# Sliding attention in a 57-place order, with per-expert sums and batch-norm sums taken out of the matmuls and the tail

### What does this kernel compute?

```
routed FFN    h = relu(norm(x) Wi^T + bi)
              twice: h = relu(h + h Ws^T + bs + h Wr[e]^T + br[e])   e = the expert of a 64-token segment
              x += h Wo^T + bo
batch-norm    y = attention(norm(x)) Wl + bl;   x += norm(x) + relu((y - mean(y)) / sqrt(var(y) + eps) * gamma + beta)
attention     mean and var of each of 64 channels over all 16 x 256 tokens
sliding       q (4 heads), k, v = projections; each divided by its root mean square, last 16 of 64 features rotated
attention     softmax over the 16 positions up to the query's; the output rotated back, then a grouped projection; x += it
```

### Which lines change?

In sliding attention `ladder` takes its spacing as an argument, 57 places, and every operation of every engine has a place of its own. The sum of squares, the inverse root (a power on GpSimd) and the scaling are split in a part for keys and values and one for queries; the back rotation is split by half. In the routed FFN the shared weights are added to each segment's expert weights, five chunks by GpSimd in linear attention, one by GpSimd and two by VectorE in the routed FFN; the shared matmuls go, and the first layer's two halves use 64 partitions each. In batch-norm attention a running sum of the lower channels and per-chunk statistics are taken as chunks finish; the upper sum stays at the end; centring and scaling are done by chunk. The core of the diff:

```diff
-            with pool.Fori(1 if N.prepared else 0, ITERS) as it:
-                norm_rstd(nc, pool, S, C, N, it)
+            if not N.prepared:
+                norm_rstd(nc, pool, S, C, N, 0)
+            pool.wait_ge(C.sem("early"), C.count("early"))
+            for c in range(CHUNKS // 2):
+                C.experts.add_shared(pool, nc.gpsimd.tensor_tensor, c)
+                C.experts.add_bias(nc, C, c)
+            norm_rstd(nc, pool, S, C, N, 1)
+            for c in range(CHUNKS // 2, CHUNKS // 2 + 1):
+                C.experts.add_shared(pool, nc.gpsimd.tensor_tensor, c)
+                C.experts.add_bias(nc, C, c)
...
+            nc.vector.tensor_tensor(C.experts.shared[:].rearrange("p (l n) -> p l n", l=2),
+                                    C["rff_shared"].rearrange("p (l n) -> p l n", l=2),
+                                    bcast(C["ident"], 1, 2), ALU.add).then_inc(C.experts.shared_ready, 1)
...
+    def add_shared(self, engine, add, c):
+
+        engine.wait_ge(self.shared_ready, 1)
+        engine.wait_ge(self.loaded[c], 16 * SEGS)
+        w = self.routed[:, c, :, 0:2 * HID]
+        add(w, w, bcast(self.shared[:], 1, SEGS), ALU.add).then_inc(self.added[c], 1)
+
+    def add_bias(self, nc, C, c):
+
+        nc.gpsimd.tensor_tensor(self.bias[:, c], self.routed[:, c, :, 2 * HID:].rearrange("p j l -> p l j"),
+                                bcast(C["rff_bs"], 2, SEGS), ALU.add).then_inc(self.added[c], 1)
...
-            for c in range(CHUNKS):
+            if not N.prepared:
+                norm_rstd(nc, pool, S, C, N, 0)
+            for c in range(CHUNKS // 2 + 1, CHUNKS):
                 pool.wait_ge(C.experts.loaded[c], 16 * SEGS)
-            nc.gpsimd.tensor_tensor(bias[:], routed[:, :, :, 2 * HID:].rearrange("p c j l -> p c l j"),
-                                    C["rff_bs"].unsqueeze(1).unsqueeze(3).broadcast_to([P, CHUNKS, 2, SEGS]), ALU.add)\
-                .then_inc(S["bias"], 1)
-            with pool.Fori(1 if N.prepared else 0, ITERS) as it:
-                norm_rstd(nc, pool, S, C, N, it)
+                C.experts.add_bias(nc, C, c)
+            C.experts.add_shared(pool, nc.gpsimd.tensor_tensor, CHUNKS // 2 + 1)
+            norm_rstd(nc, pool, S, C, N, 1)
...
+            for c in range(CHUNKS // 2 + 2, CHUNKS):
+                C.experts.add_shared(v, nc.vector.tensor_tensor, c)
...
-                        ins = nc.tensor.matmul(PS[w][:, 1, half * T:(half + 1) * T], first[:, half, :], xT[:, w],
-                                               start=True, stop=True)
-                    ins.then_inc(S["hid_ps"], 1)
+                        rows = slice(half * D, (half + 1) * D)
+                        nc.tensor.matmul(PS[w][:, half, 0:T], first[rows, :], xT[rows, w], start=True, stop=True)\
+                            .then_inc(S["hid_ps"], 1)
                 for l in range(2):
                     for w in range(W):
                         pe.wait_ge(S["h0"] if l == 0 else S["h1"], it * W + w + 1)
-                        pe.wait_ge(C.experts.loaded[it * W + w], 16 * SEGS)
-                        nc.tensor.matmul(PS[w][:, l, :], shared[:, l, :], hT[l][:, w], start=True, stop=False)
+                        pe.wait_ge(C.experts.added[it * W + w], 2)
                         for j in range(SEGS):
                             at = slice(j * SEG, (j + 1) * SEG)
                             for m0 in range(0, HID, D):
                                 ins = nc.tensor.matmul(PS[w][m0:m0 + D, l, at],
                                                        routed[:, it * W + w, j, l * HID + m0:l * HID + m0 + D],
-                                                       hT[l][:, w, at], start=False, stop=(j == SEGS - 1))
+                                                       hT[l][:, w, at], start=True, stop=True)
...
+            def channel_sums(it, w):
+                c, of = it * W + w, FT[:, bass.ds(it * (W * T) + w * T, T)]
+                vec.wait_ge(S["FT"], c + 1)
+                nc.vector.bn_stats(halves_of[:, bass.ds(c, 1), :].rearrange("p o k -> p (o k)"), of)\
+                    .then_inc(S["halves"], 1)
+                vec.wait_ge(S["lower_sum"], c + 1)
+                nc.vector.tensor_scalar(junk[lower, bass.ds(it * (W * T) + w * T, T)], of[lower, :], 0.0,
+                                        running[:, bass.ds(c, 1)], ALU.add, ALU.add,
+                                        accum_out=running[:, bass.ds(c + 1, 1)]).then_inc(S["lower_sum"], 1)
...
-            vec.wait_ge(S["FT"], CHUNKS)
-            nc.vector.tensor_scalar(junk[lower, :], FT[lower, :], 0.0, 0.0, ALU.add, ALU.add,
-                                    accum_out=total1[lower, :]).then_inc(S["sum1"], 1)
             vec.wait_ge(S["sum1_ps"], 1)
             nc.vector.tensor_copy(total2[:], PS[0][:, 0, 0:1]).then_inc(S["sum1_moved"], 1)
             vec.wait_ge(S["sum1_moved"], 1)
             nc.vector.tensor_scalar(junk[upper, :], FT[upper, :], 0.0, total2[upper, :], ALU.add, ALU.add,
                                     accum_out=total1[upper, :]).then_inc(S["sum2"], 1)
+            vec.wait_ge(S["halves"], CHUNKS)
+            nc.vector.bn_aggr(both[:], halves_of[:]).then_inc(S["aggregated"], 1)
+            vec.wait_ge(S["spread_ps"], 1)
+            nc.vector.tensor_scalar(gap[:], PS[0][:, 0, 4:5], 0.5, None, ALU.mult).then_inc(S["bn_gap"], 1)
+            nc.vector.tensor_scalar(var[:], PS[0][:, 0, 3:4], 0.5, EPS, ALU.mult, ALU.add).then_inc(S["bn_spread"], 1)
+            nc.vector.tensor_scalar(shift[:], PS[0][:, 0, 2:3], 0.5, None, ALU.mult).then_inc(S["bn_spread"], 1)
+            vec.wait_ge(S["bn_gap"], 1)
+            vec.wait_ge(S["bn_spread"], 2)
+            nc.vector.scalar_tensor_tensor(var[:], gap[:], gap[:], var[:], ALU.mult, ALU.add).then_inc(S["bn_gap"], 1)
             vec.wait_ge(S["sum2_ps"], 1)
             nc.vector.tensor_scalar(mean[:], PS[0][:, 0, 1:2], 1.0 / TOKENS, None, ALU.mult).then_inc(S["bn_mean"], 1)
             vec.wait_ge(S["bn_mean"], 1)
-            nc.vector.tensor_scalar(FT[:], FT[:], mean[:], None, ALU.subtract).then_inc(S["bn_centred"], 1)
-            vec.wait_ge(S["bn_centred"], 1)
-            nc.vector.tensor_tensor_reduce(junk[:], FT[:], FT[:], 1.0, 0.0, ALU.mult, ALU.add, total2[:])\
-                .then_inc(S["bn_squared"], 1)
-            vec.wait_ge(S["var_ps"], 1)
-            nc.vector.tensor_scalar(var[:], PS[0][:, 0, 2:3], 1.0 / TOKENS, EPS, ALU.mult, ALU.add).then_inc(S["bn_var"], 1)
+            nc.vector.tensor_tensor(shift[:], shift[:], mean[:], ALU.subtract).then_inc(S["bn_mean"], 1)
+            vec.wait_ge(S["bn_mean"], 2)
+            vec.wait_ge(S["bn_gap"], 2)
+            nc.vector.scalar_tensor_tensor(var[:], shift[:], shift[:], var[:], ALU.mult, ALU.add).then_inc(S["bn_var"], 1)
             vec.wait_ge(S["bn_rstd"], 1)
             nc.vector.tensor_tensor(gain[:], gain[:], C["bna_gamma"], ALU.mult).then_inc(S["bn_gain"], 1)
+            vec.wait_ge(S["bn_gain"], 1)
+
+            def centre_channels(c):
+                at = slice(c * T, (c + 1) * T)
+                nc.vector.tensor_scalar(FT[:, at], FT[:, at], mean[:], gain[:], ALU.subtract, ALU.mult)\
+                    .then_inc(S["centred"], 1)
+
+            for c in range(W):
+                centre_channels(c)
             vec.wait_ge(S["h_plus_x"], CHUNKS)
             for c in range(CHUNKS):
                 at = slice(c * CW, (c + 1) * CW)
                 vec.wait_ge(S["y_ps"], c + 1)
                 nc.vector.tensor_tensor(H[:, at], H[:, at], PS[c % W][:, 1, 0:CW], ALU.add).then_inc(S["h_new"], 1)
+                if c + W < CHUNKS:
+                    centre_channels(c + W)
...
-def ladder(stages, depth, then=None):
-
-    for n in range(SPACING * (CHUNKS - 1) + depth):
+def ladder(stages, spacing, then=None):
+
+    for n in range(spacing * (CHUNKS - 1) + max(k for k, _ in stages) + 1):
         for k, stage in stages:
-            if n >= k and (n - k) % SPACING == 0 and (n - k) // SPACING < CHUNKS:
-                stage((n - k) // SPACING)
+            if n >= k and (n - k) % spacing == 0 and (n - k) // spacing < CHUNKS:
+                stage((n - k) // spacing)
...
-            def root_mean_squares(c):
+            def root_kv(c):
+                pool.wait_ge(S["kv_ms"], c + 1)
+                nc.gpsimd.tensor_tensor(of_kv(rms[:, c % W]), of_kv(ms[:, c % W]), of_kv(minus_half[:]), ALU.pow)\
+                    .then_inc(S["kv_rms"], 1)
+
+            def root_q(c):
                 pool.wait_ge(S["ms"], c + 1)
-                nc.gpsimd.tensor_tensor(rms[:, c % W], ms[:, c % W], minus_half[:], ALU.pow).then_inc(S["rms"], 1)
+                nc.gpsimd.tensor_tensor(of_q(rms[:, c % W]), of_q(ms[:, c % W]), of_q(minus_half[:]), ALU.pow)\
+                    .then_inc(S["rms"], 1)
...
+            def turn_back(c, half):
+                pool.wait_ge(S["O0"] if half == 0 else S["O1"], c + 1)
```

(122 more changed lines are left out.)

36 lines of the change are left out of this document (9 added, 27 removed).

### What did one profiled run look like?

How to read it: one execution, slowest core, us unless ns; L and a number is a source line. 1 busy time by engine, 2 the same in 40 slices (tenths; PEclk the granted TensorE clock), 3 DMA queues, 4 the chain that set the end, 5 groups by cost and what they waited for, 6 DMA issues and landing times. The chain is left out here.

```text
span 939.1 us, 13121 instructions
## 1 busy us (share of the span) xinstructions
PE 696.9 (74%) x4499; PEld 466.5 (50%) x4499; DVE 517.8 (55%) x1359; ACT 341.9 (36%) x620; POOL 217.1 (23%) x195
## 2 busy tenths in 40 slices
PE   2687667978882699984767777747876978999674
PEld 1565555647661323233656666633322645886453
DVE  0144883444547556752455545327375799444597
ACT  1232112425451245442333332212334967433253
POOL 6421110130201010102344434122013566000320
PEclk9899777988996599995667666555887999999788
DMA  8652221000000100000000000033000000000001
GB/s 278 177 158 76 77 63 59 2 1 1 1 1 0 60 1 1 1 14 22 6 6 6 7 6 6 6 116 138 0 1 31 1 0 1 1 2 1 1 21 26
DMA packets 18988, 32.31 MB, mean 34 GB/s; under 512 B 6482, under 2 KB 15730, under 8 KB 18162
## 3 DMA queue, kind: packets, MB, share of 16 engines
q1 hardware_dynamic: 16370, 22.11, 7.5%
q0 software_dynamic: 2560, 9.44, 3.2%
HBM read 29.54 MB, written 1.05 MB: 33 GB/s over the span
## 5 line engine op out<-in xcount | busy, mean ns | idle before, releaser
L150 POOL TENSOR_TENSOR norm_rstd<-norm_var,minus_half 128x16 f32<-128x16 f32 x16 | 47.1, 2942 | 367.2 <-DVE norm_var L144 367.2
L1184 ACT ACTIVATE m_g<-PS,w_slot 128x512 f32<-128x512 f32 x96 | 60.7, 685 | 72.2 <-PE PS L1237 65.9
L1137 DVE TENSOR_TENSOR m_gw<-m_g,PS 128x512 f32<-128x512 f32 x96 | 61.4, 683 | 41.8 <-PE PS L1245 29.6
L1237 PE MATMUL PS<-m_xT,w_slot 64*128 64x512 f32 x192 | 71.4, 702 | 6.9 <-ACT m_g L1184 6.8
L1261 PE MATMUL PS<-m_gw,w_slot 128*64 128x512 f32 x192 | 57.7, 671 | 0.0
L246 PE MATMUL PS<-w_base,tok_windows 128*128 128x128 f32 x128 | 22.0, 347 | 28.1 <-DMA tok_windows<-in_emb,tok_ids 18.5
L1409 POOL TENSOR_TENSOR win_rms<-win_ms,win_minus_half 128x24 f32<-128x24 f32 x8 | 33.3, 4167 | 37.4 <-DVE win_ms L1467 37.4
L1974 ACT COPY rat_xf<-PS 64x512 f32 x32 | 33.7, 1052 | 5.4 <-PE PS L2030 5.2
L1245 PE MATMUL PS<-m_gT,m_sel 48*128 48x512 bf16 x96 | 24.2, 425 | 15.3 <-DVE m_gw L1137 9.6
L226 POOL DMA_INDIRECT tok_windows<-in_emb,tok_ids x32 | 30.5, 952 | 21.5 <-PE PS L257 9.2
L1696 PE MATMUL PS<-win_v,win_probT 64*128 64x65 f32 x256 | 29.7, 405 | 7.5 <-ACT win_probT L1588 6.5
(11 more groups left out here) (327 smaller groups left out, 1656.8 us busy)
## 6 DMA issues: line engine op xcount, KB each, us to landing
rff_routed<-in_routed SPq DMA_DIRECT2D x64, 129.0 KB, 2.1
rat_hf<-in_rat_den SPq DMA_DIRECT2D x1, 2048.0 KB, 7.6
rat_hf<-in_rat_num SPq DMA_DIRECT2D x1, 2048.0 KB, 13.5
w_slot<-in_w_rat SPq DMA_DIRECT2D x1, 1716.5 KB, 17.0
w_slot<-in_w_win SPq DMA_DIRECT2D x1, 1378.5 KB, 5.9
w_slot<-in_w_m SPq DMA_DIRECT2D x1, 1329.0 KB, 6.1
w_slot<-in_w_early SPq DMA_DIRECT2D x1, 1156.0 KB
out<-H SPq DMA_DIRECT2D x8, 128.0 KB, 2.2
```

What stands on the lines that cost most here:

```text
L150: nc.gpsimd.tensor_tensor(N.rstd[:], N.var[:], C.minus_half[:], ALU.pow).then_inc(S["norm_rstd"], 1)
L1137: nc.vector.tensor_tensor(gw[:, i % 2, half, :], g[:, i % 2, half, :], gate_bank[half], ALU.mult)\
L1184: nc.scalar.activation(g[:, i % 2, half, :], hid_bank[(n - 1) % 3], ACT.Gelu, bias=b1[:, s:s + 1])\
L1237: nc.tensor.matmul(hid_bank[n % 3], w1[lane(half), s, :], pair_of(xT, pair)[lane(half)], start=True, stop=True).then_inc(S["hid_ps"], 1)
```

### How long did it take before?

| | |
|---|---|
| median of 3 runs | 940.95 us (935.21 to 942.48) |
| profiled execution | 940.95 us, span 939.1 us |
| mean granted TensorE clock | 0.813 |
| busy, share of span | PE 74%, PE weight loads 50%, DVE 55%, ACT 36%, POOL 23% |
| linear attention, 80 to 147 us | PE 42.53, DVE 51.04, ACT 9.50, POOL 6.76 us busy |
| routed FFN, 147 to 204 us | PE 51.55, DVE 25.05, ACT 20.98, POOL 6.51 |
| sliding attention, 463 to 595 us | PE 99.12, DVE 69.15, ACT 42.81, POOL 54.39; granted clock 0.67 |

### What was expected?

The prediction took sliding attention's operation order as the bound, with TensorE's work bounding it afterwards. Gains of 31 + 8 + 4 us less 2 us made 41 us, so 900 us, range 878 to 922 us.

### What happened to the run time?

Run time went down by 5.9%.

| | before | after |
|---|---|---|
| median | 940.64 us (935.21 to 942.48, 4 runs) | 884.86 us (881.39 to 886.91, 4 runs) |
| ratio | | 0.9413, 95% interval 0.9384 to 0.9442 |
| span of the profiled execution | 939.1 us | 884.4 us |
| mean granted TensorE clock | 0.813 | 0.829 |

What follows compares the result with a forecast made beforehand.

Steps and rivals of the forecast that it cites:

- the 31 us for sliding attention: Sliding attention: seven periods shortened by 4.7 us each give 33 us, of which 31 are taken for a longer fill.
- the smaller terms: Outside sliding attention: routed FFN 8 us and batch norm 4 us gained, linear attention 2 us given back.
- The order bounds it, with TensorE close behind: Sliding attention: no engine fills its period; each engine's fixed operation order sets it, TensorE busy 16.51 of 21.0 us.
- TensorE's work stays and becomes the bound; I put the new period at about 17 us: Sliding attention: TensorE's busy time of 16.51 us is kept and sets the new period, about 17 us.
- Seven periods: Sliding attention, first to last back rotation: 7 x 4.7 = 33 us saved, from 21.7 us a chunk.
- The longer fill: Sliding attention: a longer fill under the 57-place order lowers the 33 us gain to 31 us.
- GpSimd was to take 2 us a chunk more: Sliding attention: the new order adds some 2 us a chunk on GpSimd, which has room.
- The splits, named beside the order as a help: Sliding attention: inverse roots and back rotation come off VectorE's waits; no separate size given.
- The routed FFN, taken at 8 us: Routed FFN: sixteen shared matmuls go, 7.8 us, pairing half-height matmuls gives about 2 us; 8 us taken.
- Batch norm, taken at 4 us: Batch norm, first sum to gain, 11.4 us: most of one sum, centring and squaring leave this path, 4 us saved.
- Linear attention, taken at 2 us back for a late norm root: Linear attention: five large adds on GpSimd may hold back its norm root, costing 2 us.
- The way to a slower kernel: TensorE at 0.66 keeps 21.7 us, fill grows half a period, GpSimd adds delay linear attention 10 us more: 952 us; slower 0.06.

### Why was the prediction right, and where it was off?

The forecast was 900 us with a range of 878 to 922 us, and faster by over 1%; the kernel takes 884.86 us. The direction and the main place were right. The sum was short by 15 us. Nearly all of that is one term, the 31 us for sliding attention, which measured 46.2 us; what the smaller terms missed by cancels.

The main cause of the outcome is the order of the operations in sliding attention. With the old order put back and all the rest of the change kept, the kernel takes 925.87 us, 41.0 us more than with the 57-place order; with sliding attention's part alone, it takes 892.69 us, against 940.45 us of the kernel before in the same comparison. The order closes TensorE's gaps. In the middle of the stage, with the gaps gone, its granted clock stays at 1.00, which shortens its own work too. There a chunk took 20.85 us before, of which TensorE was busy 16.5 us at a mean clock of 0.66; after it takes 12.2 us, busy 11.73 us at 1.00. Of the 8.7 us, 4.8 us are the same matmuls at the higher clock and 3.9 us are idle time that is gone. Over the whole stage, whose first 48 and last 57 us still run at about half clock, idle time has the larger share: 35.6 of the 46.2 us, against 10.6 us of busy time. Eight transposes of the probabilities, for example, take 1.09 us at 1.00 and, late in the stage of the run with the norm moved, 1.97 us at 0.50.

Point by point:

- "The order bounds it, with TensorE close behind": right. The new stage is TensorE's, 96% busy in the middle.
- "TensorE's work stays and becomes the bound; I put the new period at about 17 us": this is the step that failed. It took the 16.51 us of busy time as fixed, though the row it was read from showed a granted clock of 0.66. That clock came with the gaps: within one period before it was 1.00 in a stretch of 4 us in which TensorE was busy 3.93 us, it fell to 0.50 behind a wait of 1.15 us for the exponentials, and with the old order put back it alternated in the same way. The busy time at full clock is 11.73 us, and the period was 12.2 us. So the busy time had to be scaled before it could serve as a floor. The Trainium skill, "TensorE: Matmul & The Clock Gate", section "Part 1: The HAM clock gate", says that the clock has two levels and is set by how busy the engine has been of late. The trace agrees: its short windows stand at 0.50 or at 1.00 but for those in which the clock changes.
- Seven periods were to give 33 us. They gave 43.3 us (151.6 to 108.3 us between first and last back rotation, after by the second half, which like the unsplit one before needs both halves). That isn't seven times the 8.7 us of the middle: the first period took 17.4 us, mostly at half clock, and the last three 17.7 to 18.4 us, with a stall of 2.66 us and then half clock. The longer fill, taken at 2 us, did not come: from the start of the stage to the first rotation it is 40.8 us instead of 42.6, and from the last one to the end 10.2 instead of 11.3. The term was 31 us and measured 46.2 us; 10.6 of the 15.2 us between them are TensorE's busy time, which the sum held fixed, and most of the rest is the fill.
- GpSimd was to take 2 us a chunk more: it took 1.1 us more, 7.9 to 9.0 us in a middle period.
- The splits, named beside the order as a help, added nothing that shows in the kernel: without them, and with the order kept, it takes 882.32 us. A middle period is about 1 us longer without them, less in all than the clock's history shifts from run to run.
- The routed FFN, taken at 8 us: 8.5 us, by luck, since two errors cancelled. The removed shared matmuls were counted as sixteen of 0.49 us each, 7.8 us, but the trace has 32 records of them, busy 17.80 us; so TensorE's work fell by 18.0 us and not by 10. And it stopped being the path: VectorE has the next norm ahead of the second layer's bias adds, TensorE now waits 6.05 us in each of two rounds, and its mean clock in the stage fell from 0.98 to 0.80. Of the 18.0 us, 9.5 us came back as idle time.
- Batch norm, taken at 4 us: the tail is 4.0 us shorter (11.3 to 7.3 us), the whole stage 5.6 us. With the stage in its old form and only sliding attention changed, it was 2.5 us shorter than in the profile before (98.7 against 101.2 us), so 3.1 to 5.6 us is what the stage gives. The routed FFN, batch norm and linear attention together were to give 10 us; by the medians they give 7.8 us (892.69 us without them, 884.86 us with).
- Linear attention, taken at 2 us back for a late norm root: 4.1 us back, in the main for another reason. GpSimd's queue did not hold the root; it started 2.0 us late because its input came late from VectorE. Two groups of VectorE operations were held while GpSimd added 2048 elements a partition, 0.19 to 2.40 us and 1.42 to 4.23 us. The Trainium skill, "SBUF — State Buffer", section "SBUF: two separate sides", states that VectorE and GpSimd share a pair of ports under an exclusive lock, and that a VectorE operation with two SBUF inputs needs it against a GpSimd operation that reads SBUF: by that the held operations are the expected ones. The trace agrees: the subtraction ends within 0.1 us of the add, and operations with at most one SBUF input beside the adds take their usual times, such as 2.12 us for the statistics. It isn't so beside every GpSimd operation: the residual add at 100.22 us, with two SBUF inputs, took its usual 0.42 us while GpSimd was in a 2.92 us power.
- The way to a slower kernel was a period that stays at 21.7 us with the clock at 0.66. Something near it happens when the splits are kept and the old order is put back: a period of 20.7 us at a mean clock of 0.75. Even so that kernel takes 925.87 us, less than before: the rest of the change still gains, and the additions cost linear attention some 4 us and not 12.

What also stopped the gain: the statistics of the next stage's norm sit in the steady part and hold up one rotation. TensorE idles 2.66 us, and the last 57 us of the stage run at 0.50. With that work moved behind the last row maxima the kernel takes 873.34 us, 11.5 us less; by the traces 8.5 us of the gain stand behind the stall, and the rest may be an earlier rise of the clock. The clock still fell to 0.50, 4 us later.

### What carries over to other kernels?

Before TensorE's busy time is used as the floor of a reordered stage, look at the granted clock beside it, in slices shorter than a period: where it changes between 0.5 and 1.0, the busy time itself will shrink once the gaps close, and the floor is that of the slices at 1.0. Here the order was changed on all engines together; one engine's alone was not tried. Then look at what else the queues carry, such as work for the next stage: one 3 us block in the middle cost 8.5 us here. Count matmuls by the records of the trace and not by the lines of the program: here each 32-bit shared matmul was two. Work moved to an idle GpSimd isn't free to VectorE; look for operations with both inputs in SBUF that run beside it.

### What did the runs show of the hardware?

- The clock's history differs between runs of the same instructions. In the kernel after it stood at 0.50 until about 458 us, 48 us into the stage, with TensorE busy without a break for the last 14 us of that. In the run with the norm moved, which issues the same up to there, it had risen once between 430 and 436 us and was at 1.00 from about 443 us. The first two periods took 30.3 us in the one and 25.3 us in the other. A difference of 5 us in this stage can thus come from the clock alone.
- Three falls of the clock followed TensorE gaps of 1.15 us (before), 2.66 us (after) and about 0.5 us (norm moved). But with the old order put back it stood at 1.00 through a gap of 1.16 us in one period and for another 3.5 us behind it. The length of the last gap alone doesn't tell when it falls; what does is open.
- The 32 score matmuls of 48 columns took 1.99 us at a clock of 1.00 and 3.65 us at 0.50.
- Each shared f32 matmul of the program, 128 x 512, left two matmul records of 0.59 us with a weight load each.
- A GpSimd addition of 2048 f32 elements a partition took 4.17 us, one of 256 elements 0.73 us; VectorE made two of 2048 elements in 4.54 us.
- The holding goes both ways: beside those two VectorE additions, three GpSimd additions of 16 elements took 4.67 us, against 0.23 to 0.40 us each elsewhere.
